# A decoder on one core: tails of layer norms on GpSimd, batches without a loop, the chain's state in PSUM

## The chip, the cores and the metric

One core of a Trainium2 chip runs the whole kernel. The metric is device time in microseconds (us), from the launch's start to its end, and less is better. Engines are named TensorE (PE), VectorE (DVE), ScalarE (ACT), GpSimd (POOL) and SyncE (SP, which only issues transfers). PE, ACT and DVE reach SBUF and PSUM; in this kernel GpSimd works on SBUF alone.

## The reference

A decoder of two layers on x of 8 batches x 256 positions x 256 features, six blocks in all. Behind each block comes the same layer norm of the sum:

```python
def _layernorm(x, axis=-1, eps=1e-05):
    m = jnp.mean(x, axis=axis, keepdims=True)
    v = jnp.var(x, axis=axis, keepdims=True)
    return (x - m) / jnp.sqrt(v + eps)

x = _layernorm(x + _L0_attn_ref(...))    # selective scan: h = (1 + A dt) h + B dt x, 16 states
x = _layernorm(x + _L0_xattn_ref(...))   # a recurrence over the positions:
#   inp = retained @ Wi.T + bi; gate = sigmoid(inp @ Wg.T + bg)
#   state = tanh((gate * state + (1 - gate) * inp) @ A.T + inp @ Bm.T); out = state @ Wo.T + bo
x = _layernorm(x + _L0_ffn_ref(...))     # quantised gate/up/down, 256 -> 1024 -> 256
x = _layernorm(x + _L1_attn_ref(...))    # its own layer norm, 16 heads, causal, 8 batches
x = _layernorm(x + _L1_xattn_ref(...))   # its own layer norm, 16 heads of 64, over the context
x = _layernorm(x + _L1_ffn_ref(...))     # 4 experts
```

## The kernel before

**Front (0 to about 970 us).** The 256 positions are cut into four chunks of 64 (`NCH = 4`, index s). In chunk s the selective scan runs in 64 steps, each for one of 16 states and one of 4 groups of channels. A step is: GpSimd makes the drive `dbx` (L1738, 128 x 512); ACT makes the decays `abar` in the two banks `gbank` and carries `hstate`; DVE runs two scans (L1211) and multiplies the result by a row of C (`hc`, L1219); PE adds `hc` into four `ybank`s (L1868).

In the same 64 steps of chunks 1 to 3 the recurrence of the chunk before, the *chain*, is woven in, one position per step. DVE forms gate times state twice, in 32 bits as `gsf` (L1191) and in 16 bits as `gs2[:, 0]` (L1192, named gs in rows), and behind `hc` their difference `gs2[:, 1]` (`second_half`, L1185). PE multiplies both by the parts of A into `cbank[u % 2]` (L1827), a matmul of 496 columns (L1836) fills its time between the two, and ACT takes tanh of columns 0 to 15 twice: to `s_cur` (L745) for the next step and to `states` (L747). `gsf`, `s_cur` and `gsc` (named work) lie in SBUF. GpSimd makes drive j once `second_half` of step j - 1 is done (L1733 to L1738). The last chain runs alone after chunk 3 (64 steps, 850 to 945 us).

**Feed-forward (975 to 1108 us), self-attention (1108 to 1478 us), cross-attention (1478 to 1886 us).** Each goes over the 8 batches with `over_batches`: batch 0, a hardware loop of three turns with two batches each, batch 7. The order on each engine is written out by hand. Attention goes by pairs of heads, p = 0 to 7. In a pair DVE takes the reciprocal of the sums (L1455), scales four pieces of the weights (`a_e` or `x_e`, L1459), takes maxima of a later pair (L1445) and copies one of two transposed heads (`pt`, L1469); PE makes the scores of pair p + 2, transposes the scaled weights (L2068, L2153) and multiplies those of pair p - 1 with the values (L2084; L1767 in cross-attention); ACT takes the exponentials.

What lies beside the pairs is placed by name. DVE does `norm_start` of the next batch's own norm before pair 0 ("early", 0), and `norm_end` of it behind pair 0 ("late", 0), which PE needs in pair 2; `att_bias` of the batch before at ("late", 1), `att_sum` with its `norm_start` at ("late", 2), and its `norm_end` at ("late", 4). In the feed-forward `norm_start` of batch b - 1 stands between the two halves of batch b and `norm_end` behind them.

`norm_start` is two statistics (L1356), two aggregates (L1360) and variance plus epsilon (`lub`, L1362). `norm_end` (L1365 to L1375) is two integer steps that guess the inverse root (L1367, L1368), three Newton steps of three instructions of 128 x 2 (L1370 to L1372), each waiting for the one before, and two scalings of 128 x 256 (L1374).

**Experts (1886 to 2103 us).** Eleven tiles without a loop. The change leaves them as they are.

## Time and profile before

| | us |
|---|---|
| median of 3 runs | 2098.92 (2097.74 to 2101.0) |
| profiled execution, its own time | 2105.51 |
| its span, first to last instruction | 2103.7 |
| busy PE / DVE / ACT / POOL | 1766.2 / 1547.8 / 971.2 / 365.2 |

The mean granted clock of TensorE was 0.888 of full speed. The rest of a page is read like this: busy time says how long an engine had an instruction in work, the idle column of a group says what the engine waited for ahead of it, and the timeline gives start and duration. Small DVE instructions overlap by their fixed parts, so where an engine is full it is the distance from start to start that counts, not the duration.

### The profile page before, as it was taken

The page shows a single profiled execution, that of the slowest core. Times are in us where ns is not written, and L with a number is a line of the kernel's source. Part 1 is how long each engine was busy: PE and PEld are TensorE (multiplying, and loading weights), DVE is VectorE, ACT ScalarE, POOL GpSimd, SP SyncE. Part 2 cuts the span into 40 slices and gives each one's busy share as a digit, 9 for nine tenths or more (in the row PEclk, how much of TensorE's full clock was granted, in tenths as well). Part 3 has the DMA queues.
Part 4 walks back from the last instruction along what each step waited for, and adds up shares of the span by engine and source line. Part 5 has one row for each costly group of instructions (what it writes and reads, how often), then busy time and mean ns, then how long its engine had stood idle before and what let it go on. Part 6 is the DMA issues. An engine that isn't in the chain of part 4 may idle for free.

```text
span 2103.7 us, 43710 instructions
## 1 busy us (share of the span) xinstructions
PE 1766.2 (84%) x12807; PEld 1104.3 (52%) x12838; DVE 1547.8 (74%) x4762; ACT 971.2 (46%) x3251; POOL 365.2 (17%) x302
## 2 busy tenths in 40 slices
PE   7999999989998998584656887888698888985995
PEld 3555455545544554462334555555466665654884
DVE  5899599779968995337885677777567676752786
ACT  4666366446644662123552554454355454531231
POOL 1454055315522551000000000000000000020111
PEclk9999999999999999556776898887899999997998
DMA  6554122112211220105800000000011111113320
GB/s 243 154 150 136 42 51 60 31 53 64 63 34 28 62 61 1 70 1 176 170 0 1 1 2 0 1 0 1 0 41 41 41 40 40 41 36 125 109 80 9
DMA packets 55878, 118.75 MB, mean 56 GB/s; under 512 B 9358, under 2 KB 23567, under 8 KB 51024
## 3 DMA queue, kind: packets, MB, share of 16 engines
q1 hardware_dynamic: 53936, 113.19, 17.9%
q0 software_dynamic: 1824, 4.21, 0.6%
q8 instruction: 47, 0.77, 0.1%
q14 instruction: 71, 0.58, 0.1%
HBM read 84.83 MB, written 31.24 MB: 55 GB/s over the span
## 4 chain that ended last, share of the span: by engine, by line
PE 63%; DVE 24%; issue 8%; ACT 4%; DMA 1%; DVEq 1%; SPq 1%; POOL 0%; ACTq 0%; POOLq 0%
PE gbank L1767 21%; PE ybank L1868 11%; PE cbank L1827 8%; PE cbank L1767 6%; PE ybank L1767 4%; PE cbank L2153 2%; PE cbank L2068 2%; PE cbank L1836 2%; DVE x_e L1459 2%; PE cbank L1820 2%; DVE a_e L1459 1%; PE gbank L2084 1%; DVE x_nm L1445 1%; PE ybank L2056 1%; DVE a_nm L1445 1%
## 5 line engine op out<-in xcount | busy, mean ns | idle before, releaser
L1738 POOL TENSOR_TENSOR dbx<-um,bc 128x512 f32<-128x512 f32 x256 | 326.9, 1277 | 469.4 <-DVEq L1124 199.7
L1211 DVE TENSOR_TENSOR_SCAN scan_out<-gbank,dbx 128x260 f32<-128x260 f32 x512 | 326.7, 677 | 7.1 <-DVE ctxT L1157 3.6
L1868 PE MATMUL ybank<-scan_out,ident 128*128 128x512 f32 x512 | 286.1, 641 | 1.9 <-DVE scan_out L1219 1.8
L1827 PEld LDWEIGHTS cbank<-gs,a_part 128*128 128x128 bf16 x5120 | 163.5, 98 | 219.2 <-DVE gs L1192 158.2
L723 ACT ACTIVATE gbank<-ee,a_coef 128x256 f32<-128x256 f32 x512 | 244.0, 476 | 52.2 <-DVE scan_out L1211 30.4
L1827 PE MATMUL cbank<-gs,a_part 128*128 128x8 f16 x5120 | 200.4, 168 | 28.7 <-DVE gs L1192 26.5
L1750 POOL DMA_INDIRECT moved<-x_row,r_desti x16 | 16.0, 997 | 1095.4 <-issue 1068.4
L1219 DVE TENSOR_TENSOR scan_out<-scan_out,bc 128x512 f32<-128x512 f32 x256 | 174.7, 683 | 11.5 <-PE ybank L1868 9.9
L745 ACT ACTIVATE s_cur<-cbank 128x16 f32<-128x16 f32 x256 | 47.1, 184 | 211.7 <-PE cbank L1827 211.7
L883 ACT ACTIVATE x_e<-ybank,x_nm 128x256 f32<-128x256 f32 x256 | 117.9, 484 | 4.1 <-ACT x_xnT L905 2.1
L2153 PE MATMUL cbank<-ident,x_e 128*128 128x128 f32 x512 | 78.2, 302 | 46.3 <-DVE x_e L1459 46.3
L2068 PE MATMUL cbank<-ident,a_e 128*128 128x128 f32 x384 | 70.7, 331 | 50.2 <-DVE a_e L1459 50.2
L883 ACT ACTIVATE a_e<-ybank,a_nm 128x128 f32<-128x128 f32 (+1 forms) x256 | 103.9, 424 | 7.4 <-DVE a_nm L1445 5.2
L1445 DVE TENSOR_REDUCE x_nm<-ybank 128x2 f32<-128x512 f32 x128 | 82.0, 682 | 34.3 <-PE ybank L2142 34.3
L1191 DVE TENSOR_TENSOR gsf<-work,s_cur 128x16 f32<-128x16 f32 x256 | 59.2, 231 | 63.6 <-ACT s_cur L745 51.1
L2153 PEld LDWEIGHTS cbank<-ident,x_e 128*128 128x128 f32 x512 | 62.5, 153 | 66.1 <-issue 52.3
L1868 PEld LDWEIGHTS ybank<-scan_out,ident 128*128 128x128 f32 x512 | 83.1, 192 | 25.0 <-issue 14.8
L1820 PE MATMUL cbank<-pparts,identb 128*128 (+1 forms) x768 | 80.2, 179 | 16.8 <-DVEq L1320 10.4
L1445 DVE TENSOR_REDUCE a_nm<-ybank 128x1 f32<-128x128 f32 (+1 forms) x256 | 73.1, 348 | 22.7 <-PE ybank L2059 22.5
L2068 PEld LDWEIGHTS cbank<-ident,a_e 128*128 128x128 f32 x384 | 53.3, 169 | 65.6 <-issue 48.9
L897 ACT ACTIVATE x_pt<-cbank 128x512 f32<-128x512 f32 x64 | 38.4, 600 | 104.6 <-PE cbank L2153 104.5
L1820 PEld LDWEIGHTS cbank<-pparts,identb 128*128 128x128 bf16 x768 | 62.0, 102 | 37.3 <-issue 19.1
(290 smaller groups left out, 3547.8 us busy)
## 6 DMA issues: line engine op xcount, KB each, us to landing
bc<-bcd SPq DMA_DIRECT2D x64, 512.0 KB, 4.9
kv_d<-x2c SPq DMA_DIRECT2D x64, 256.0 KB, 2.1
w<-in_w SPq DMA_DIRECT2D x11, 1024.0 KB, 4.7
moved<-empty SPq DMA_DIRECT2D x1, 8995.0 KB, 54.4
x_kT<-kv_d SPq DMA_DIRECT2D x8, 1024.0 KB, 5.3
x_v<-kv_d SPq DMA_DIRECT2D x8, 1024.0 KB, 7.3
m_xs<-moved SPq DMA_DIRECT2D x11, 257.0 KB, 3.2
xTc<-in_xT SPq DMA_DIRECT2D x4, 512.0 KB, 4.6
```

The lines of the kernel that those rows point to most:

```text
L723: act.activation(abar[h][:, :, 1:], btc(ee[:, u % 4, :])[:, 4 * h:4 * h + 4, :], ACT.Identity, scale=a_coef[:, bass.ds(j, 1)], bias=1.0).t ...
L883: ins = act.activation(w["e"][:, n % 4, lo:hi], banks[n % 4][:, lo:hi], ACT.Exp, bias=w["nm"][:, n, h:h + 1], accum_out=w["sm"][:, n, h:h ...
L1211: dve.tensor_tensor_scan(hh[:, u % 2, q].rearrange("p b t -> p (b t)"), abar[h][:, :, :].rearrange("p b t -> p (b t)"), dbx[:, u % 2, q].r ...
L1219: dve.tensor_tensor(btc(hc[:, u % 2, :]), hh[:, u % 2, :, 1:], btc(bc[:, u // 4, 1, :]), ALU.mult).then_inc(hc_ready, 1)
L1445: ins = dve.tensor_reduce(out, scores, AX.X, ALU.max, negate=True)
L1738: pool.tensor_tensor(dbx[:, u % 2, :, 1:], btc(um[:, u % 4, :]), btc(bc[:, u // 4, 0, :]), ALU.mult).then_inc(drive_done, 1)
L1767: ins = pe.matmul(out, lhs, rhs, start=start and q == 0, stop=stop and q == n - 1, skip_group_check=skip)
L1820: pe.matmul(cbank[u % 2][:, 0:16], identb[:, :], pparts[:, bass.ds(j, 1), q, :].rearrange("p o c -> p (o c)"), start=q == 0, stop=False, s ...
L1827: ins = pe.matmul(cbank[u % 2][:, m * B:(m + 1) * B], a_parts[a][:, k, m * P:(m + 1) * P], gs2[:, g, k * B:(k + 1) * B], start=False, stop ...
L1868: pe.matmul(ybank[u % 4][:, :], ident[:, :], hc[:, u % 2, :], start=False, stop=True, skip_group_check=True).then_inc(hc_used, 1)
L2068: ins = pe.transpose(banks[4 + n % 2][:, c], w["e"][:, n % 4, c], ident[:, :])
L2153: ins = pe.transpose(banks[4 + n % 2][:, kt * S + h * P:kt * S + (h + 1) * P], w["e"][:, n % 4, h * S + kt * P:h * S + (kt + 1) * P], iden ...
```

## The change

1. **Chain.** In chunks 1 to 3 ACT writes the state into columns 16 to 31 of the chain's own bank, and DVE writes the 32-bit product into columns 32 to 47, so `s_cur` and `gsf` in SBUF are used only at the first and last step and in the last, lone chain. DVE makes the 16-bit product first and the 32-bit one second, and waits for the second tanh (`st_copied`) instead of the first. PE starts on the 16-bit product alone. The filler matmul shrinks from 496 to 448 columns.
2. **Drive.** GpSimd makes drive j in all chunks once `hc` of step j - 2 is done; it no longer waits for `second_half` of step j - 1.
3. **Norms.** In the feed-forward for batches 0 to 6, in self- and cross-attention for the own norm of batches 1 to 7 and the closing norm of batches 0 to 6 (7 + 14 + 14 = 35 norms), the two integer steps move into `norm_start`, and GpSimd does the Newton steps (four instructions each, twelve in all) and the two scalings. DVE waits for it (`norms_over`) before the next norm's `norm_start` and before `att_bias`.
4. **Loops.** `over_batches` writes all eight batches out on ACT, DVE and PE; the three loops on each of them are gone. SP keeps its loop.

```diff
-def over_batches(eng, body, own=None, per=0):
-    body(Batch(0), True, False)
-    with eng.Fori(0, B // 2 - 1) as j:
...
+def over_batches(body):
+    for b in range(B):
+        body(Batch(b), b == 0, b == B - 1)
...
-                            act.activation(s_cur[:, u % 2, :], cbank[u % 2][:, 0:16], ACT.Tanh,
-                                           scale=1.0 / GSC).then_inc(tanh_done, 1)
+                            kept = s_cur[:, u % 2, :] if s == NCH or (last and u == 7) else cbank[u % 2][:, 16:32]
+                            act.activation(kept, cbank[u % 2][:, 0:16], ACT.Tanh, scale=1.0 / GSC).then_inc(tanh_done, 1)
...
+                def product_of(u):
+                    return gsf[:, :] if s == NCH else cbank[(u + 1) % 2][:, 32:48]
...
-                    dve.wait_ge(gs_first, tt + 1)
-                    dve.tensor_tensor(gs2[:, 1, :], gsf[:, :], gs2[:, 0, :], ALU.subtract).then_inc(gs_ready, 1)
+                    dve.wait_ge(gs_whole, tt + 1)
+                    dve.tensor_tensor(gs2[:, 1, :], product_of(u), gs2[:, 0, :], ALU.subtract).then_inc(gs_ready, 1)
...
-                    dve.wait_ge(tanh_done, 64 * (s - 1) + j + 1)
+                    if first or s == NCH:
+                        dve.wait_ge(tanh_done, 64 * (s - 1) + j + 1)
+                        state = s_cur[:, (u + 1) % 2, :]
+                    else:
+                        dve.wait_ge(st_copied, 64 * (s - 1) + j + 2)
+                        state = cbank[(u + 1) % 2][:, 16:32]
...
-                    dve.tensor_tensor(gsf[:, :], g, s_cur[:, (u + 1) % 2, :], ALU.mult)
-                    dve.tensor_tensor(gs2[:, 0, :], g, s_cur[:, (u + 1) % 2, :], ALU.mult).then_inc(gs_first, 1)
+                    dve.tensor_tensor(gs2[:, 0, :], g, state, ALU.mult).then_inc(gs_first, 1)
+                    dve.tensor_tensor(product_of(u), g, state, ALU.mult).then_inc(gs_whole, 1)
...
+                link(dve.tensor_scalar(lub[:, :], mvb[:, :, 1], eps, None, ALU.add))
                 link(dve.tensor_scalar(l2b[:, :].bitcast(I32), lub[:, :].bitcast(I32), 1, None, ALU.logical_shift_right))
                 link(dve.tensor_scalar(l1b[:, :].bitcast(I32), l2b[:, :].bitcast(I32), -1.0, ROOT, ALU.mult, ALU.add))
+                if shared:
+                    dve.sem_inc(ln_seeded, 1)
+                    tails += 1
...
                         if (when, p) == ("early", 0):
-                            norm_start(both(nxt), 1e-6)
-                        if (when, p) == ("late", 0):
-                            norm_end(halves(w["xn"]), both(nxt))
-                            dve.sem_inc(a_xn, 1)
+                            norms_over()
+                            norm_start(both(nxt), 1e-6, True)
...
                         if (when, p) == ("late", 2):
-                            att_sum(prev, 0.1)
-                        if (when, p) == ("late", 4):
-                            norm_end(both(prev), halves(resb))
+                            att_sum(prev, 0.1, True)
...
-                        if s:
-                            pool.wait_ge(gs_ready, 64 * (s - 1) + j + 1)
-                        else:
-                            pool.wait_ge(hc_ready, j + 4)
+                        pool.wait_ge(hc_ready, 64 * s + j + 4)
...
+                pool.wait_ge(ln_seeded, seeded)
+                root = l1b
+                for _ in range(3):
+                    link(pool.tensor_tensor(l2p[:, :], root[:, :], root[:, :], ALU.mult))
+                    link(pool.tensor_tensor(l2p[:, :], l2p[:, :], lub[:, :], ALU.mult))
+                    link(pool.tensor_scalar(l2p[:, :], l2p[:, :], -0.5, 1.5, ALU.mult, ALU.add))
+                    link(pool.tensor_tensor(l1p[:, :], l2p[:, :], root[:, :], ALU.mult))
+                    root = l1p
+                for h in range(2):
+                    own.did(pool.tensor_scalar(dst[h], src[h], mvb[:, h, 0:1], l1p[:, h:h + 1], ALU.subtract, ALU.mult))
```

DVE in a scan step of chunk 1. Before, the two products read `work` (the gates) and `s_cur`:

```order
L1191 TENSOR_TENSOR gsf<-work,s_cur 128x16
L1192 TENSOR_TENSOR gs<-work,s_cur 128x16
L1219 TENSOR_TENSOR scan_out<-scan_out,bc 128x512
L1185 TENSOR_TENSOR gs<-gsf,gs 128x16
L1211 SCALAR_TENSOR_TENSOR scan_out<-gbank,dbx 128x260 x2
```

The same step now:

```order
L1198 TENSOR_TENSOR gs<-work,cbank 128x16
L1199 TENSOR_TENSOR cbank<-work,cbank 128x16
L1226 TENSOR_TENSOR scan_out<-scan_out,bc 128x512
L1187 TENSOR_TENSOR gs<-cbank,gs 128x16
L1218 SCALAR_TENSOR_TENSOR scan_out<-gbank,dbx 128x260 x2
```

The count is the same; the two products have changed places and each of the three small ones now has one operand in PSUM.

DVE in self-attention, the closing norm at ("late", 4), before (rows of the three Newton steps that repeat are left out):

```order
L1469 COPY a_pt<-cbank 128x384
L1367 TENSOR_SCALAR l2b<-lub 128x2
L1368 TENSOR_SCALAR l1b<-l2b 128x2
L1370 TENSOR_TENSOR l2b<-l1b 128x2
L1371 SCALAR_TENSOR_TENSOR l2b<-l2b,lub 128x2
L1372 SCALAR_TENSOR_TENSOR l1b<-l2b,l1b 128x2
...
L1374 TENSOR_SCALAR x_row<-resb,mvb,l1b 128x256 x2
L1455 RECIPROCAL a_rr<-a_sm 128x4
```

The place ahead of pair 0, now:

```order
L1366 BN_STATS stats<-x_row 128x6 x2
L1370 BN_AGGR mvb<-stats 128x2 x2
L1372 TENSOR_SCALAR lub<-mvb 128x2
L1373 TENSOR_SCALAR l2b<-lub 128x2
L1374 TENSOR_SCALAR l1b<-l2b 128x2
L1471 RECIPROCAL a_rr<-a_sm 128x4
```

Between a copy of `pt` and the next reciprocal nothing of a norm stands any more at ("late", 0) and ("late", 4); the two integer steps have moved ahead, in front of the reciprocal of pair 0 and of pair 3.

GpSimd, where it went from the last drive to a transfer before, has 35 such tails now (the first of them):

```order
L1769 TENSOR_TENSOR l2p<-l1b 128x2
L1770 TENSOR_TENSOR l2p<-l2p,lub 128x2
L1771 TENSOR_SCALAR l2p<-l2p 128x2
L1772 TENSOR_TENSOR l1p<-l2p,l1b 128x2
...
L1775 TENSOR_SCALAR x_row<-resb,mvb,l1p 128x256 x2
```

The four small ones stand three times; `l2p` and `l1p` are GpSimd's own tiles, and the DVE reuses `mvb`, `lub` and `l1b` only after the tail.

## Rows read from the trace of the kernel before

**Rows 1.** Busy us (count) of PE, PEld, DVE, ACT, POOL; granted clock: both attention stages.

```profile
1108.00:1478.00 370.00, 297.75 (x1888) 192.11 (x1888) 259.75 (x1022) 173.54 (x664) 0.00 (x0) 0.83 0.00 1
1478.00:1886.00 408.00, 344.37 (x2124) 241.70 (x2125) 271.07 (x845) 204.01 (x665) 10.63 (x11) 0.94 0.09 35
```

**Rows 2.** Timeline of one step in the second chunk: GpSimd and VectorE (start, duration).

```profile
322.01 1.27 POOL L1738 TENSOR_TENSOR dbx<-um,bc 128x512 f32<-128x512 f32 x1 [0.88 <-DVE gs L1185]
...
323.05 0.26 DVE L1191 TENSOR_TENSOR gsf<-work,s_cur 128x16 f32<-128x16 f32 x1
323.23 0.16 DVE L1192 TENSOR_TENSOR gs<-work,s_cur 128x16 f16<-128x16 f32 x1
323.32 0.68 DVE L1219 TENSOR_TENSOR scan_out<-scan_out,bc 128x512 f32<-128x512 f32 x1
...
323.92 0.16 DVE L1185 TENSOR_TENSOR gs<-gsf,gs 128x16 f16<-128x16 f32 x1
```

**Rows 3.** The same step: TensorE's weight loads of the chain and what they waited for.

```profile
323.45 0.37 PEld L1827 LDWEIGHTS cbank<-gs,a_part 128*128 128x128 bf16 x12 [0.69 <-DVE gs L1192]
...
324.13 0.27 PEld L1827 LDWEIGHTS cbank<-gs,a_part 128*128 128x128 bf16 x8 [0.30 <-DVE gs L1185]
```

**Rows 4.** Timeline of one step of the last chain stretch, VectorE.

```profile
882.09 0.17 DVE L1191 TENSOR_TENSOR gsf<-work,s_cur 128x16 f32<-128x16 f32 x1 [0.53 <-ACT s_cur L745]
882.18 0.17 DVE L1192 TENSOR_TENSOR gs<-work,s_cur 128x16 f16<-128x16 f32 x1
```

**Rows 5.** Timeline of the feed-forward stage, VectorE.

```profile
977.83 1.54 DVE L1403 SCALAR_TENSOR_TENSOR f_hv<-ybank,qv,f_sg 128x512 f32<-128x512 f32 x2 [4.29 <-PE ybank L1767]
...
992.32 1.41 DVE L1403 SCALAR_TENSOR_TENSOR f_hv<-ybank,qv,f_sg 128x512 f32<-128x512 f32 x2 [4.04 <-PE ybank L1767]
...
1005.21 0.16 DVE L1367 TENSOR_SCALAR l2b<-lub 128x2 int32<-128x2 int32 x1
...
1007.37 0.74 DVE L1374 TENSOR_SCALAR x_row<-resb,mvb,l1b 128x256 f32 x2
1008.24 1.41 DVE L1403 SCALAR_TENSOR_TENSOR f_hv<-ybank,qv,f_sg 128x512 f32<-128x512 f32 x2
```

**Rows 6.** Timeline of the first attention stage, TensorE, one batch.

```profile
1209.98 0.93 PE L2068 MATMUL cbank<-ident,a_e 128*128 128x128 f32 x6 [0.94 <-DVE a_e L1459]
...
1217.55 1.54 PE L2068 MATMUL cbank<-ident,a_e 128*128 128x128 f32 x6 [2.04 <-DVE a_e L1459]
...
1227.87 1.54 PE L2068 MATMUL cbank<-ident,a_e 128*128 128x128 f32 x6 [2.90 <-DVE a_e L1459]
1229.33 1.49 PE L2084 MATMUL gbank<-a_pt,a_vm 128*32 128x256 f32 x8
```

**Rows 7.** Busy time by stretch: two batches of each attention stage, project to project.

```profile
1195.51:1236.54 41.03, 33.87 (x237) 22.06 (x237) 32.00 (x128) 21.63 (x83) 0.00 (x0) 0.92 0.00 1
1236.54:1280.71 44.17, 36.16 (x237) 23.21 (x237) 32.19 (x128) 21.75 (x83) 0.00 (x0) 0.85 0.00 1
1613.12:1664.18 51.06, 43.53 (x260) 30.59 (x261) 33.74 (x105) 24.93 (x82) 0.00 (x0) 0.93 0.11 42
1664.18:1712.20 48.02, 41.81 (x260) 29.66 (x261) 33.54 (x105) 24.92 (x82) 0.00 (x0) 0.96 0.12 44
```

**Rows 8.** Timeline of the second attention stage, TensorE.

```profile
1627.52 1.10 PE L2153 MATMUL cbank<-ident,x_e 128*128 128x128 f32 x8 [0.72 <-DVE x_e L1459]
...
1630.64 1.09 PE L2153 MATMUL cbank<-ident,x_e 128*128 128x128 f32 x8
...
1647.28 1.88 PE L2153 MATMUL cbank<-ident,x_e 128*128 128x128 f32 x8 [1.92 <-DVE x_e L1459]
```

**Rows 9.** Timeline of VectorE while GpSimd issues indirect transfers.

```profile
1866.72 0.99 DVE L1374 TENSOR_SCALAR x_row<-resb,mvb,l1b 128x256 f32<-128x256 f32 x2
```

**Rows 10.** Groups of instructions, GpSimd: count, busy us, mean ns, idle before.

```profile
L1738 POOL TENSOR_TENSOR dbx<-um,bc 128x512 f32<-128x512 f32 x256 | 326.9, 1277 | 469.4 <-DVEq L1124 199.7 <-DVE gs L1185 192.1 <-DVE scan_out L1219 67.6
...
L1726 POOL IOTA empty<- 128x1 int32 x1 | 0.1, 119 | 0.0
```

More of the change, by code:

```diff
@@ L966, in _ @@
             exps(b0, 0)
-            over_batches(act, a_body, own, per=16)
+            over_batches(a_body)
             a_sums(Batch(B - 1), 1)
@@ L1009, in _ @@
             exps(b0, 0)
-            over_batches(act, x_body, own, per=4)
+            over_batches(x_body)
             x_sums(Batch(B - 1), 3)
@@ L1361, in norm_start, with norms_over, norm_end @@
                 own.wait()
-                own.did(dve.tensor_scalar(lub[:, :], mvb[:, :, 1], eps, None, ALU.add))
-            def norm_end(dst, src):
-                own.wait()
+                link(dve.tensor_scalar(lub[:, :], mvb[:, :, 1], eps, None, ALU.add))
                 link(dve.tensor_scalar(l2b[:, :].bitcast(I32), lub[:, :].bitcast(I32), 1, None, ALU.logical_shift_right))
                 link(dve.tensor_scalar(l1b[:, :].bitcast(I32), l2b[:, :].bitcast(I32), -1.0, ROOT, ALU.mult, ALU.add))
+                if shared:
+                    dve.sem_inc(ln_seeded, 1)
+                    tails += 1
+            def norms_over():
+                if tails:
+                    dve.wait_ge(ln_done, tails)
+            def norm_end(dst, src):
                 for _ in range(3):
@@ L1427, in ffn @@
                 if not first:
-                    ffn_sum(b.near(-1))
+                    ffn_sum(b.near(-1), True)
                 ffn_hidden(b, 1)
-                if not first:
-                    norm_end(both(b.near(-1)), halves(resb))
             ffn_in(Batch(0))
-            over_batches(dve, ffn, own, per=72)
+            over_batches(ffn)
             b0, b7 = Batch(0), Batch(B - 1)
-            ffn_sum(b7)
+            ffn_sum(b7, False)
             norm_end(both(b7), halves(resb))
@@ L1638, in _ @@
             top(b0, 1)
-            over_batches(dve, x_body, own, per=96)
+            over_batches(x_body)
             att_bias(b7, "b_out2")
-            att_sum(b7, tg[:, :])
+            att_sum(b7, tg[:, :], False)
             w = m_b
```

93 lines of the change are left out of this document (61 added, 32 removed).

## The prediction

> **What bounds the kernel now.** I read the page's busy shares, then busy time by stretch, and in each stretch the timeline, to see which wait ends last there.
>
> In the scan steps of chunks 1 to 3 VectorE is full. GpSimd's drive shows the period: 1.27 us of work and 0.88 of waiting, 2.15 a step [rows 2]. VectorE's part is seen from start to start: 0.18 from `gsf` to the 16-bit product, 0.09 on to `hc`, 0.60 to `second_half`, and the rest two scans. Both groups of the chain's matmuls wait for VectorE, 0.69 and 0.30 us [rows 3], so TensorE follows. `gsf` is odd: it lasts 0.26 us and ends at 323.31, just behind the drive, which ends at 323.28 [rows 2]. In the lone chain, with GpSimd idle, the same instruction lasts 0.17 and the next starts 0.09 behind it [rows 4]. So `gsf`, which reads two tiles in SBUF, stands behind the drive for 0.09 us in each step.
>
> In the feed-forward VectorE is full: one batch took 15.92 us (992.32 to 1008.24), of which the tail of the norm 3.03 (1005.21 to 1008.24) [rows 5].
>
> In the attention stages TensorE has most to do, 297.75 of 370 and 344.37 of 408 us [rows 1], but it stops in each batch because VectorE, at a norm, is late with scaled weights: 0.94, 2.04 and 2.90 us in one batch of self-attention [rows 6], 0.72 and 1.92 in cross-attention [rows 8]. Behind the longer stops it runs at a lower clock: the same six transposes last 1.54 us instead of 0.93 [rows 6], eight 1.88 instead of 1.09 [rows 8]; the mean granted clock was 0.83 in the first stage and 0.94 in the second [rows 1].
>
> **The change part by part.**
>
> *Scan steps.* The first product now reads one tile in SBUF and one in PSUM, so I expect no wait behind the drive: 0.18 becomes 0.09. The drive starts one small instruction earlier, and at 1.27 us just ends as `hc`, the one step instruction left with two SBUF operands, wants to start; some steps will lose a little there. 0.08 x 192 = 15 us. No row shows a small VectorE instruction that writes PSUM, or ScalarE writing the state there. From below I take 0.09 x 192 = 17 us of gain; from above that the three PSUM operands cost back the 0.09, so nothing; I take the near end, since the scans read `gbank` in PSUM and follow at the same distances. The wait for the second tanh hides behind the scans. The shorter filler is covered by the 0.30 us wait [rows 3]. TensorE's other work has only a few hundredths of a microsecond of slack a step, so less than 0.08 may be seen.
>
> *Lone chain.* The 16-bit product goes first; TensorE starts one start-to-start distance earlier, 0.09 us [rows 4], and its twenty matmuls run without a gap before and so set the end. 0.09 x 64 = 6 us.
>
> *Feed-forward.* Of the 3.03 us, 0.40 (two integer steps of 0.2) move into `norm_start`: VectorE saves 2.6 a batch. But batch 0, which had no norm, still took 14.49 us (977.83 to 992.32) with 4.04 of waiting for TensorE [rows 5]: the ring through quantising, transposing and the next gate product holds it. So only 15.92 - 14.49 = 1.4 us a batch, less 0.1 for a GpSimd that blocks a scaling here and there: 1.3 x 7 = 9, and 1 more from the loop: 10. If TensorE's clock stayed up it would be up to 2.6 x 7 = 18.
>
> *Self-attention.* Two tails of 2.6 us leave VectorE in each batch. What it is worth is read from TensorE's stops: 0.94 and 2.90 go, and with the long one a slow spell of 0.6 on the transposes and as much on the next product (1.49 for eight matmuls, [rows 6]); 5.1 in all. The stop of 2.04 comes from `norm_start` and stays, 0.4 longer. That is 4.7 a batch, taken for seven batches: 33. The loop's way back costs 44.17 - 41.03 = 3.1 us [rows 7] and is passed twice; for leaving it I take 2 more, between nothing and another 3.1: 8. Together 41.
>
> *Cross-attention.* The stops of 0.72 and 1.92 go [rows 8], and the slow spell with 0.8 on the transposes (1.88 against 1.09 [rows 8]) and, by the same ratio, 0.8 on the product behind; less 0.4 for the longer `norm_start`: 3.8 x 7 = 27. The loop: 51.06 - 48.02 = 3.0 [rows 7], twice, 6. Together 33.
>
> *GpSimd's tail.* It has twelve small steps and two scalings. Bounds for a small step: 0.12 us (an `iota` of one column) and 1.27 (the drive of 512 columns) [rows 10]. Taking the drive's time as a fixed part plus one that grows with the columns, 0.2 to 0.3 with its wait is my estimate, near the low row, because two columns are nearer to one than to 512; a scaling is at most half a drive, 0.6. So the tail is 12 x 0.25 + 1.2 = 4.2 us (2.7 to 16.4). In self-attention `att_bias`, which now waits for it, stands two pairs of heads behind, about 8 us (two eighths of the 33.87 us that TensorE is busy in a batch [rows 7]); queued behind that wait are the scaled weights of pair 2. In cross-attention the room is about 10 us (two eighths of 41.81 [rows 7]). The tail is hidden.
>
> *Blocking.* Scalings on VectorE get in GpSimd's way and it in theirs. While GpSimd issued transfers, a pair of scalings lasted 0.99 us [rows 9] against 0.74 undisturbed [rows 5]. I take 0.6 us for each of the 28 tails in attention, 17 us in all; bounds 0 and 1.7 us.
>
> The Trainium skill ("SBUF — State Buffer", Who interferes with whom) calls the pair of ports that VectorE shares with GpSimd an exclusive lock, held for a whole instruction, and names `tensor_scalar` in a two-port mode as one that wants it. By that rule each of the fourteen instructions of a tail could hold up a scaling of weights for its own whole length; the row of 0.99 agrees in kind, and shows a quarter of a microsecond.
>
> **The sum.** 15 + 6 + 10 + 41 + 33 - 17 = 88 us. Against the profiled execution's own 2105.5 that is 2017.5. It was 6.6 us above the median of the runs shown, so for the median 2098.9 - 88 = 2011.
>
> **Rivals.**
>
> *Blocking eats the gain* of the norms in attention: 1.7 us per tail instead of 0.6, 28 x 1.1 = 31 us more: 2042. For it: each pair of heads has four scalings on VectorE. Against: a small step holds the port only for a moment.
>
> *The clock comes up.* With the long stops gone TensorE stays fast in self-attention (0.83 before [rows 1]) and in the feed-forward: about 8 us more there and 15 to 20 here: 1985.
>
> *TensorE or ScalarE bounds attention at once.* Only the loops, the scan and the feed-forward count, and half of the stops come back elsewhere: 88 - 35 = 53 gained, 2046. The stops were measured on TensorE itself, which speaks against it.
>
> *GpSimd's tail is late.* A small step near the drive's 1.27 makes the tail 16.4 us. Then each `att_bias` waits 16.4 - 8 = 8.4 us in self-attention and 6 in cross-attention, 7 x 14.4 = 101: more than all is given back, 2011 + 101 = 2112, slower than before. The point from which it decides is a tail of 15.3 us, 1.2 us a small step; from 8 us on (0.6 a step) it begins to cost.
>
> *The change doesn't do what it says*: PSUM operands bring no speed and the written-out batches wait for their instructions as the loop did at its way back. The scan's 15 and the loops' 15 us fall away: 2041. The experts and the last batch of each stage are written out already and show no such stops.
>
> **How the numbers follow.** Forecast 0.48; clock comes up 0.17; blocking 0.13; bound at once 0.08; does not do what it says 0.08; late tail 0.05, near 2112; the last 0.01 is for an unseen wait. The range is 1973 to 2055: the low end is 2011 less 17 (no blocking), 8 (feed-forward in full) and 13 of the clock; the high end takes 31 for blocking and 13 of the scan. A measurement of this kernel tells 0.2% from no change. Faster by more than that is 0.94, within it 0.02, slower 0.04.
>
> **What would show each step right or wrong.** In the scan the first product lasts 0.16 or 0.17 us while the drive runs, and the drive's work and waiting add up to 2.07; if it is still 2.15, that step is wrong. The lone chain's distance per step falls by 0.09. The feed-forward takes 14.5 us a batch. TensorE's stops of 0.94 and 2.90 are gone and the batch takes 36 to 37 us in self-attention and 44 to 45 in cross-attention; DVE shows no wait for GpSimd ahead of `att_bias`. A tail on GpSimd lasts 4 to 5 us. The prediction fails if such a wait stands there, if scaled weights last clearly longer than before, or if new stops of equal size stand elsewhere on TensorE.

## The result and the profile after

The changed kernel took 1990.67 us (median of 4 runs, 1988.59 to 1995.96), beside 2099.96 for the kernel before (4 runs, 2097.74 to 2107.16): a ratio of 0.948, 95% interval 0.945 to 0.951. It is 109 us faster; 88 were forecast. The profiled execution took 1988.85 us with a span of 1987.1, against 2105.51 and 2103.7.

To see where the 116.6 us between the two spans went I cut each trace at the first start of the same transposes on TensorE: of `f_xq` (feed-forward), `a_xn` (self-attention), `x_xn` (cross-attention) and `m_xs` (experts). In self-attention and cross-attention that start lies some 6 us behind the borders used in [rows 1].

| us | front | feed-forward | self-attention | cross-attention | experts |
|---|---|---|---|---|---|
| before | 973.9 | 140.4 | 369.3 | 437.0 | 183.1 |
| after | 951.3 | 129.5 | 324.4 | 398.8 | 183.1 |
| gain | 22.6 | 10.9 | 44.9 | 38.2 | 0.0 |
| forecast | 21 | 10 | 41 | 33 | 0 |

The forecast then took 17 off for blocking, and no such loss shows. Windows of the changed kernel by these marks (length, busy time of PE, PEld, DVE, ACT, POOL with counts, granted clock, DMA), last chain, feed-forward, self-attention, cross-attention:

```profile
840.40:922.70 82.30, 75.82 (x1512) 53.00 (x1512) 36.95 (x215) 18.54 (x126) 0.00 (x0) 0.50 0.00 0
951.31:1080.84 129.53, 74.02 (x417) 39.05 (x417) 103.68 (x285) 67.46 (x96) 34.53 (x98) 0.79 0.54 134
1080.84:1405.25 324.41, 281.26 (x1889) 183.88 (x1889) 232.34 (x864) 172.68 (x664) 72.10 (x196) 0.86 0.00 1
1405.25:1804.00 398.75, 343.67 (x2168) 241.94 (x2168) 251.49 (x729) 204.88 (x667) 85.30 (x212) 0.95 0.12 45
```

Beside [rows 1] TensorE's busy time is smaller at the same number of matmuls: 281 instead of 298 us in self-attention. That part of the gain is clock: 0.86 instead of 0.83.

**The scan step.** Timeline of the changed kernel, the same place as [rows 2] and [rows 3]; start and duration, in brackets the wait ahead:

```profile
322.30 1.27 POOL L1745 TENSOR_TENSOR dbx<-um,bc 128x512 f32<-128x512 f32 x1 [0.76 <-DVE scan_out L1226]
...
323.41 0.15 DVE L1198 TENSOR_TENSOR gs<-work,cbank 128x16 f16<-128x16 f32 x1
323.47 0.17 DVE L1199 TENSOR_TENSOR cbank<-work,cbank 128x16 f32<-128x16 f32 x1
323.55 0.69 DVE L1226 TENSOR_TENSOR scan_out<-scan_out,bc 128x512 f32<-128x512 f32 x1
323.61 0.53 PEld L1878 LDWEIGHTS cbank<-gs,a_part 128*128 128x128 bf16 x12 [0.48 <-DVE gs L1198]
...
324.15 0.17 DVE L1187 TENSOR_TENSOR gs<-cbank,gs 128x16 f16<-128x16 f32 x1
...
324.38 0.27 PEld L1878 LDWEIGHTS cbank<-gs,a_part 128*128 128x128 bf16 x8 [0.21 <-DVE gs L1187]
```

The drive's work and wait add up to 2.03 instead of 2.15. From the first product to the next start it is 0.06 instead of 0.18 us; the rest of the step is unchanged (0.08, 0.60 and the scans). The drive still ends (323.57) behind the start of the first product, which no longer cares.

**A tail on GpSimd.** Timeline of GpSimd in one batch of self-attention, the first two and the last small steps and the scalings:

```profile
1191.09 0.19 POOL L1769 TENSOR_TENSOR l2p<-l1b 128x2 f32<-128x2 f32 x1 [8.47 <-DVEq L1376]
1191.37 0.20 POOL L1770 TENSOR_TENSOR l2p<-l2p,lub 128x2 f32<-128x2 f32 x1
...
1194.46 0.20 POOL L1772 TENSOR_TENSOR l1p<-l2p,l1p 128x2 f32<-128x2 f32 x1
1194.76 2.54 POOL L1775 TENSOR_SCALAR x_row<-resb,mvb,l1p 128x256 f32<-128x256 f32 x2
```

A small step takes 0.28 us from start to start, and a scaling 1.27, as much as a drive of twice the columns: a tail of 6.2 us.

**The attention stages.** TensorE's stops in that batch (compare [rows 6]), the GpSimd tail of the own norm, and VectorE's wait ahead of `att_bias`:

```profile
1186.57 1.00 PE L2119 MATMUL cbank<-ident,a_e 128*128 128x128 f32 x6 [0.20 <-DVE a_e L1475]
...
1210.53 1.46 PE L2119 MATMUL cbank<-ident,a_e 128*128 128x128 f32 x6 [1.87 <-DVE a_e L1475]
...
1215.29 1.01 PE L2119 MATMUL cbank<-ident,a_e 128*128 128x128 f32 x6 [0.36 <-DVE a_e L1475]
```

```profile
1214.46 0.19 POOL L1769 TENSOR_TENSOR l2p<-l1b 128x2 f32<-128x2 f32 x1 [17.16 <-DVEq L1376]
...
1218.06 2.58 POOL L1775 TENSOR_SCALAR a_xn<-x_row,mvb,l1p 128x256 f32<-128x256 f32 x2
...
1221.68 0.76 DVE L1493 TENSOR_TENSOR resb<-gbank,rows 128x256 f32<-128x256 f32 x2 [1.81 <-PE gbank L1818]
```

The stops of 0.94 and 2.90 are gone. The one of 2.04 stays at 1.87; ahead of it VectorE prepares the values of the next batch (`a_gt` and `a_vm`, 1207.52 to 1209.49). `norm_start` of the own norm comes only behind it (1212.50), ahead of the stop of 0.36, which was 0.27 before. VectorE around the stop of 2.04 (TensorE goes on at 1217.55) in the kernel before:

```profile
1215.82 0.61 DVE L1509 TENSOR_SCALAR a_vm<-a_vm,a_gt 128x256 f32<-128x256 f32 x2 [0.16 <-DVE a_vm L1504]
1216.66 0.18 DVE L1455 RECIPROCAL a_rr<-a_sm 128x4 f32<-128x4 f32 x1 [0.23 <-DVE a_vm L1509]
...
1219.60 0.74 DVE L1356 BATCH_NORM_STATS2 stats<-x_row 128x6 f32 x2
```

`att_bias` waits for TensorE's product and not for GpSimd, but only just: the tail ends at 1220.64, `att_bias` starts at 1221.68. The room (from the tail's start to `att_bias`) was 7.2 us and the tail took 6.2. In cross-attention two stops of a batch are left, one behind `norm_start` and one behind `att_bias`:

```profile
1549.53 1.18 PE L2204 MATMUL cbank<-ident,x_e 128*128 128x128 f32 x8 [1.57 <-DVE x_e L1475]
...
1564.29 1.18 PE L2204 MATMUL cbank<-ident,x_e 128*128 128x128 f32 x8 [1.18 <-DVE x_e L1475]
```

They are not those of [rows 8]. The batch of [rows 8] holds the loop's way back; one without it had 0.71, 1.10, 3.17 and 0.99 us before, of which these are the two in the middle, behind `norm_start` and behind the own norm's tail:

```profile
1689.09 1.11 PE L2153 MATMUL cbank<-ident,x_e 128*128 128x128 f32 x8 [1.10 <-DVE x_e L1459]
...
1695.45 1.96 PE L2153 MATMUL cbank<-ident,x_e 128*128 128x128 f32 x8 [3.17 <-DVE x_e L1459]
```

So the stops at the two tails (0.71 and 3.17) are gone, and the other two grew from 1.10 to 1.57 and from 0.99 to 1.18. They leave no slow clock behind them: eight transposes last 1.18 us, not 1.96.

### The profile page after: what moved, and what is told of

Read it like the earlier page. It is cut to its first block, busy times and chain, and to the rows that moved or that the text cites. A ratio compares the mean times of both kernels' runs of the same rounds, so it can differ in the third digit from the quotient of the medians.

```text
span 1987.1 us, 42103 instructions
## 1 busy us (share of the span) xinstructions
PE 1716.7 (86%) x12838; PEld 1096.0 (55%) x12838; DVE 1462.1 (74%) x4377; ACT 968.2 (49%) x3251; POOL 542.1 (27%) x792
## 4 chain that ended last, share of the span: by engine, by line
PE 62%; DVE 23%; issue 6%; ACT 6%; DVEq 1%; DMA 1%; SPq 1%; ACTq 0%; POOL 0%; POOLq 0%
PE gbank L1818 23%; PE ybank L1919 8%; PE cbank L1818 6%; PE cbank L1878 5%; PE ybank L1818 5%; DVE scan_out L1218 4%; PE cbank L2204 2%; PE cbank L2119 2%; PE gbank L2135 2%; PE ybank L2107 2%; PE ybank L2193 2%; DVE x_nm L1461 1%; DVE x_e L1475 1%; PE cbank L1887 1%; DVE gs L1198 1%
## 5 line engine op out<-in xcount | busy, mean ns | idle before, releaser
L1878 PEld LDWEIGHTS cbank<-gs,a_part 128*128 128x128 bf16 x5120 | 175.7, 99 | 185.5 <-DVE gs L1198 121.2
L1878 PE MATMUL cbank<-gs,a_part 128*128 128x8 f16 x5120 | 199.4, 168 | 24.9 <-DVE gs L1198 17.3
L1769 POOL TENSOR_TENSOR l2p<-l1b 128x2 f32<-128x2 f32 x35 | 6.8, 193 | 753.4 <-DVEq L1376 753.4
L1226 DVE TENSOR_TENSOR scan_out<-scan_out,bc 128x512 f32<-128x512 f32 x256 | 175.4, 685 | 12.6 <-PE ybank L1919 10.9
L1871 PE MATMUL cbank<-pparts,identb 128*128 (+1 forms) x768 | 80.0, 179 | 14.9 <-DVEq L1327 14.9
L2204 PE MATMUL cbank<-ident,x_e 128*128 128x128 f32 x512 | 74.0, 287 | 19.0 <-DVE x_e L1475 19.0
L2119 PE MATMUL cbank<-ident,a_e 128*128 128x128 f32 x384 | 66.4, 315 | 21.5 <-DVE a_e L1475 21.5
L744 ACT ACTIVATE cbank<-cbank 128x16 f32<-128x16 f32 x189 | 31.6, 167 | 106.7 <-PE cbank L1878 106.7
L1818 PE MATMUL ybank<-m_xT,w 128*128 128x256 f32 x352 | 80.4, 387 | 0.7 <-ACT m_xT L1020 0.7
L2204 PEld LDWEIGHTS cbank<-ident,x_e 128*128 128x128 f32 x512 | 56.5, 143 | 41.7 <-DVE x_e L1475 34.9
L1818 PE MATMUL gbank<-w_o,m_hT 128*128 128x256 f32 x352 | 77.9, 379 | 0.9 <-ACT m_hT L1027 0.9
L1475 DVE TENSOR_SCALAR x_e<-x_e,x_rr 128x256 f32<-128x256 f32 x256 | 76.7, 363 | 2.3
```

The lines of the kernel that those rows point to most:

```text
L1226: dve.tensor_tensor(btc(hc[:, u % 2, :]), hh[:, u % 2, :, 1:], btc(bc[:, u // 4, 1, :]), ALU.mult).then_inc(hc_ready, 1)
L1818: ins = pe.matmul(out, lhs, rhs, start=start and q == 0, stop=stop and q == n - 1, skip_group_check=skip)
L1871: pe.matmul(cbank[u % 2][:, 0:16], identb[:, :], pparts[:, bass.ds(j, 1), q, :].rearrange("p o c -> p (o c)"), start=q == 0, stop=False, s ...
L1878: ins = pe.matmul(cbank[u % 2][:, m * B:(m + 1) * B], a_parts[a][:, k, m * P:(m + 1) * P], gs2[:, g, k * B:(k + 1) * B], start=False, stop ...
L2119: ins = pe.transpose(banks[4 + n % 2][:, c], w["e"][:, n % 4, c], ident[:, :])
L2204: ins = pe.transpose(banks[4 + n % 2][:, kt * S + h * P:kt * S + (h + 1) * P], w["e"][:, n % 4, h * S + kt * P:h * S + (kt + 1) * P], iden ...
```

## The parts one by one

**Chain and drive alone.** The kernel before with the diff's first two parts (state, product, order, filler, the drive's wait), nothing else.

> The kernel before with only the parts on the chain and the drive: state and 32-bit product in the chain's PSUM bank, 16-bit product first, the drive waiting for hc of two steps back; loops and norms as before. Theory (the terms of the prediction add up, as the marks of the changed kernel's trace say, whose feed-forward begins 22.6 us earlier): 22 to 23 us faster than before, a scan step of 2.02 to 2.03 us instead of 2.15, nothing changed behind the front. Rival (the front gains from the other parts too, a shorter program for instance): less than 18 us, and the rest appears in the kernel that has only the loops written out.

Measured: 2080.7 us (6 runs), ratio 0.993 (0.989 to 0.996), so 8 to 23 us faster, 14 by the medians, where 22 to 23 were expected. A scan step took 2.02 to 2.03 us. By the trace the front took 956.6 us, 17.3 less than before, the feed-forward 140.4 and self-attention 369.0, as before. That is a little under the rival's 18, but the rest isn't found where the rival puts it: with the loops alone (below) the front took 972.8 us, 1.1 less than before. With chain and loops it took 953.0, so the front is only read to some 4 us.

**Loops alone.**

```diff
-    body(Batch(0), True, False)
-    with eng.Fori(0, B // 2 - 1) as j:
...
+    for b in range(B):
+        body(Batch(b), b == 0, b == B - 1)
```

> The kernel before with the three loops over batches written out on ScalarE, VectorE and TensorE; all norms stay on VectorE in their old places. Theory by the prediction's terms: 3.1 us for each way back (two in each attention stage) and a little for leaving: 8 + 6 + 1 = 15 us faster. Rival (the surplus of 21 us over the forecast lies in the loops: every way in, back and out stops all engines, and TensorE's clock falls behind it): 30 us or more faster, and batch periods of self-attention that are all near 41 us.

Measured: 2085.3 us (10 runs), ratio 0.995 (0.994 to 0.997): 7 to 13 us. The stages took 138.8 (feed-forward), 356.4 (self) and 432.9 us (cross), together 18.7 less than before. From one `a_xn` to the next it was 40.6, 41.2, 40.6, 41.3, 40.6 us in batches 2 to 7, where the kernel before shows 41.0, 44.2, 41.1, 44.2, 43.1: each way back had cost 3 us and leaving the loop 2.5. (In cross-attention a way back had cost 3 us too, and leaving shows nothing.) The windows of the two attention stages:

```profile
1111.56:1467.95 356.39, 290.77 (x1888) 187.85 (x1889) 257.81 (x1018) 172.93 (x664) 0.00 (x0) 0.85 0.00 1
1467.95:1900.80 432.85, 355.94 (x2169) 248.57 (x2170) 277.42 (x883) 204.99 (x667) 15.94 (x16) 0.92 0.11 42
```

TensorE's time without work (length less busy time) fell by 6.0 and 5.5 us against before; the remaining 7 us of self-attention are busy time, that is clock. The rival's 30 us are excluded. (The profiled execution of the kernel before, 2105.5 us, was itself at the long end of its runs, 2086 to 2107, so the stages of that trace hold a few microseconds that its median, 2095 beside these kernels, doesn't.)

**Both.**

> Both of the above, that is the changed kernel with every norm back on VectorE in its old place. Theory: the parts add up, 37 us faster than before if the loops give 15; the norms on GpSimd are then the rest to 109 us, 72, where the prediction had 52 (69 without its blocking term). Rival (loops give 30 or more): 52 faster, norms 57.

Measured: 2057.8 us (4 runs), ratio 0.983 (0.980 to 0.986), 36 us faster (29 to 43), near the 37 expected. But the 37 were added up from larger parts than were measured: by the medians chain and loops alone gave 14 and 10 us. Either some 13 us come only with both, or the parts lie at the upper ends of their intervals (23 and 13); no run tells which. The stages behind the front took 137.3, 354.5 and 429.4 us. What is left to the changed kernel is the norms on GpSimd:

| us | front | feed-forward | self-attention | cross-attention | sum |
|---|---|---|---|---|---|
| chain and loops, less after | 1.7 | 7.8 | 30.1 | 30.6 | 70.2 |
| of it TensorE without work | | | 19.3 | 21.4 | |
| of it TensorE's clock | | | 10.7 | 9.3 | |

So the norms gave 68.5 us behind the front, where the forecast had 9 + 33 + 27 = 69 and took off 17 for blocking. This is their share as the last part added; the norms alone, on the kernel before, were never run.

## Does GpSimd's work get in VectorE's way?

Behind each tail in attention:

```diff
+                for _ in range(4 if seeded > B - 1 else 0):
+                    link(pool.tensor_scalar(junk[:, :], junk[:, :], l1p[:, 0:1], l1p[:, 1:2], ALU.subtract, ALU.mult))
```

> The changed kernel; GpSimd does four more scalings of 128 x 256 into a tile that nobody reads behind each of the 28 tails of the attention stages, 112 in all, some 142 us more of GpSimd's time, and nobody waits for them. Theory (blocking between GpSimd and VectorE is a tenth or two of a microsecond for a scaling and hidden in VectorE's idle time): at most 5 us slower than the changed kernel. Rival (the prediction's term, 0.6 us on the path for a tail with two scalings, holds and something else outweighed it): 112 x 0.3 = 34 us slower.

Measured: 1987.1 us (4 runs), ratio 0.950 (0.946 to 0.953): no slower than the changed kernel. Groups of instructions of this kernel, and the same scaling of weights in the changed one (last row); busy us, mean ns of one:

```profile
L1783 POOL TENSOR_SCALAR junk<-junk,l1p 128x256 f32<-128x256 f32 x112 | 139.9, 1249 | 15.9 <-POOL x_row L1777 3.5 <-POOL x_xn L1777 2.0 <-POOL a_xn L1777 2.0
L1476 DVE TENSOR_SCALAR a_e<-a_e,a_rr 128x128 f32<-128x128 f32 (+1 forms) x256 | 69.7, 339 | 2.3
```

```profile
L1475 DVE TENSOR_SCALAR a_e<-a_e,a_rr 128x128 f32<-128x128 f32 (+1 forms) x256 | 66.4, 323 | 2.3
```

140 us more of GpSimd's work cost VectorE 3.3 us on `a_e` and 2.1 on `x_e` (370 instead of 363 ns), and the stages nothing (325.1 and 399.2 us). The prediction's 0.6 us per tail is refuted: `a_e` took 323 ns after and 316 before, `x_e` 363 and 350, which is 5.1 us of VectorE's time for all 28 tails, about 0.2 for each, and another 5.4 us on top cost the stages nothing.

By the rule of the Trainium skill that the prediction weighed ("SBUF — State Buffer", Who interferes with whom) a GpSimd instruction that holds the shared ports stops a two-port scaling for its whole length, 1.25 us here. The rows show less, and they decide: the longest single scaling of `a_e` took 0.56 us, in this trace as in the changed kernel's, against 0.35 before, and the longest of `x_e` 0.60 here and 0.63 in the changed kernel, where most take 0.35. So one scaling was held up for 0.2 to 0.3 us at most, and the longest set of four took 1.44 us instead of 1.01 (`a_e`) and 1.62 instead of 1.14 (`x_e`). Whether these scalings ran in a two-port mode no row tells.

## What freed the scan step

Two things changed at once: the drive starts 0.08 us earlier, and the product has an operand in PSUM. Three kernels separate them.

State and product in SBUF, new wait of the drive:

```diff
-                            kept = s_cur[:, u % 2, :] if s == NCH or (last and u == 7) else cbank[u % 2][:, 16:32]
+                            kept = s_cur[:, u % 2, :]
...
-                    return gsf[:, :] if s == NCH else cbank[(u + 1) % 2][:, 32:48]
+                    return gsf[:, :]
...
-                    if first or s == NCH:
+                    if True:
```

> The changed kernel with the chain's state and 32-bit product back in SBUF (s_cur, gsf) in all steps; the 16-bit product still first and the drive still started by hc of two steps back. In the kernel before, the drive had 0.23 us to run when the first product started and cost it 0.09 (0.18 to the next start instead of 0.09); in the changed kernel it has 0.15 left at that point (it starts 0.08 earlier), so, if a product with two SBUF operands waits for the drive's end and loses what exceeds 0.14, it loses 0.01 here. Theory one (the wait behind the drive is the cause, and the earlier drive alone takes most of it away): a scan step of about 2.06 us, 0.04 x 192 = 7 us slower than the changed kernel. Theory two (only the operand in PSUM frees the product): 2.14 to 2.20 us a step, 23 us or more slower.

Operands in PSUM, old wait of the drive:

```diff
-                        pool.wait_ge(hc_ready, 64 * s + j + 4)
+                        if s:
+                            pool.wait_ge(gs_ready, 64 * (s - 1) + j + 1)
+                        else:
+                            pool.wait_ge(hc_ready, j + 4)
```

> The changed kernel, but the drive of step j waits again for the second half of step j - 1, 0.08 us later than hc of that step. Theory one and two alike let the first product pass, since it has one operand in PSUM; the question is hc, whose two operands lie in SBUF and which would start 0.09 us ahead of the drive's end. Theory one (a VectorE instruction loses only what exceeds 0.14 us): 2.02 to 2.03 us a step, no change. Theory two (hc takes the product's place as the one that waits): 2.11 us a step, 16 us slower than the changed kernel.

And both edits, so that of the chain's change only the order and the shorter filler are left:

> The changed kernel with state and product in SBUF in all steps and with the drive waiting for the second half again; of the chain's change only the order of the two products is left. Theory (two conditions have to meet: a product with both operands in SBUF, and a drive that has more than 0.14 us left to run when it starts): 2.13 to 2.15 us a step, as in the kernel before. Rival (the order of the products or the shorter filler matmul made the step shorter): 2.06 us or less, as with the earlier drive.

Measured, median distance of two drives in chunks 1 to 3:

| us a step | drive waits for `second_half` | drive waits for `hc` |
|---|---|---|
| state and product in SBUF | 2.15 | 2.06 |
| state and product in PSUM | 2.03 | 2.02 |

GpSimd and VectorE with operands in SBUF; first with the drive's new wait, then with the old one:

```profile
320.52 1.26 POOL L1745 TENSOR_TENSOR dbx<-um,bc 128x512 f32<-128x512 f32 x1 [0.80 <-DVE scan_out L1226]
...
321.65 0.17 DVE L1198 TENSOR_TENSOR gs<-work,s_cur 128x16 f16<-128x16 f32 x1
321.74 0.16 DVE L1199 TENSOR_TENSOR gsf<-work,s_cur 128x16 f32<-128x16 f32 x1
```

```profile
321.77 1.27 POOL L1748 TENSOR_TENSOR dbx<-um,bc 128x512 f32<-128x512 f32 x1 [0.89 <-DVE gs L1187]
...
322.81 0.26 DVE L1198 TENSOR_TENSOR gs<-work,s_cur 128x16 f16<-128x16 f32 x1
322.99 0.16 DVE L1199 TENSOR_TENSOR gsf<-work,s_cur 128x16 f32<-128x16 f32 x1
```

With 0.23 us of the drive left (323.04 less 322.81) the product with two operands in SBUF lasts 0.26 and the next starts 0.18 behind it; with 0.13 left it lasts 0.17 and costs 0.09. So the wait behind the drive is real, it is worth 0.09 us, and either edit alone removes it. PSUM brings 0.03 more, since the next instruction follows after 0.06 instead of 0.09; why, no run tells. And `hc`, with two operands in SBUF and 0.09 us of the drive left under the old wait, lost nothing. Theory one held in all three.

The whole times were 2001.3 us (2 runs), 1997.4 (2 runs) and 2021.5 (one run). They don't rank the first two: in self-attention, whose code is the same in all, these kernels took 331.6, 333.3 and 332.1 us where the changed one took 324.4. With the same instructions in it that stage moves by 9 us between these traces, and TensorE's busy time with it (281 to 291 us for the same matmuls), so smaller differences there decide nothing. (One trace of each kernel was taken.) The fronts, 954.1, 951.9 and 969.7 us beside 951.3, agree with the table.

## How long may a tail be?

```diff
                 pool.wait_ge(ln_seeded, seeded)
+                for _ in range(34 if seeded > B - 1 else 0):
+                    link(pool.tensor_tensor(junk[:, 0:2], junk[:, 2:4], junk[:, 2:4], ALU.mult))
```

> The changed kernel with 34 more small GpSimd steps (128 x 2, into a tile nobody reads) ahead of each of the 28 tails of the attention stages, each waiting for the one before: 34 x 0.28 = 9.5 us on the measured 6.2, a tail of 15.7 us. By the prediction's rival a tail of 15.3 us gives all of the gain back: the kernel would be as slow as before, 2095 to 2110. By the changed kernel's trace the room before att_bias is 7.2 us in self-attention and 13.4 in cross-attention, so att_bias stands 8.5 and 2.3 us late in each batch: 7 x 10.8 = 76 us, of which VectorE and TensorE catch up a part in their idle time: 50 to 76 us slower than the changed kernel, 2040 to 2066.

> The changed kernel with 10 more small GpSimd steps ahead of each of the 28 tails in attention: 2.8 us, a tail of 9.0. Measured room before att_bias: 7.2 us in self-attention, 13.4 in cross-attention. Theory (what exceeds the room is paid in full on TensorE, what is under it costs nothing, as with 34 more steps): self-attention 7 x 1.8 = 13 us and a little of slow clock longer, cross-attention the same: 2000 to 2006. Rival (a longer tail costs from the first step on, by blocking or a later own norm): both stages longer.

Measured with 34 more: 2085.2 us (8 runs), ratio 0.993 (0.991 to 0.996), 95 us slower than the changed kernel and above my 2040 to 2066. One batch of self-attention on GpSimd, VectorE and TensorE (L1496 is where VectorE frees the bank behind `att_bias`):

```profile
1196.13 9.67 POOL L1770 TENSOR_TENSOR junk<-junk 128x2 f32<-128x2 f32 x34 [6.89 <-DVEq L1377]
...
1209.24 2.43 POOL L1779 TENSOR_SCALAR a_xn<-x_row,mvb,l1p 128x256 f32<-128x256 f32 x2
```

```profile
1211.83 0.76 DVE L1494 TENSOR_TENSOR resb<-gbank,rows 128x256 f32<-128x256 f32 x2 [10.30 <-POOLq L1781]
```

```profile
1212.79 1.08 PE L2056 MATMUL gbank<-ident,a_xn 128*128 128x128 f32 x4 [8.30 <-DVEq L1496]
1213.66 1.49 PE L2123 MATMUL cbank<-ident,a_e 128*128 128x128 f32 x6
```

The tail takes 15.5 us (1196.13 to 1211.67), `att_bias` waits 10.30 instead of 1.81, and TensorE stands still for 8.30: it needs the bank at once. Self-attention took 388.7 us (64.3 more; 53 of them TensorE without work, 11 clock) and cross-attention 426.3 (27.6 more). With 10 more the whole took 2002.3 us (2 runs), and TensorE waits 1.71 us at that place. Stages:

```profile
1083.50:1415.00 331.50, 274.58 (x1889) 180.97 (x1889) 230.55 (x864) 172.25 (x664) 100.72 (x336) 0.89 0.00 1
1415.00:1813.60 398.60, 342.95 (x2169) 242.02 (x2169) 248.92 (x729) 204.93 (x667) 111.27 (x352) 0.95 0.12 46
```

TensorE's time without work rose by 13.8 us in self-attention (56.9 against 43.1; 13 expected), while cross-attention stayed. What exceeds the room is paid in full as time without work, and what is under it is free. The stage as a whole grew by only 7.1 us, though: TensorE's busy time fell from 281.3 to 274.6, at a clock of 0.89 instead of 0.86. Behind the new stops of 1.71 us a slow stretch follows only two of six. So a further stop doesn't always cost clock. With 34 more it did: behind a stop of 8.30 the six transposes take 1.49 us, and busy time rose by 11 and 8 us. My 34-step expectation failed at "catch up a part": of the 76 us that the rooms gave, 73 appear as TensorE's time without work (53 and 20), and the slower clock comes on top.

## Which stops are left, and a faster kernel

The own norm is started a batch earlier, behind pair 4, where VectorE has idle time:

```diff
-                        if (when, p) == ("early", 0):
+                        if first and (when, p) == ("early", 0):
                             norms_over()
                             norm_start(both(nxt), 1e-6, True)
...
+                    if b.index + 2 < B and (when, p) == ("late", 4):
+                        norms_over()
+                        norm_start(both(b.near(2)), 1e-6, True)
```

The same in cross-attention; GpSimd's tails are listed in the new order.

> The changed kernel with the own norm of a batch started one batch earlier: norm_start of batch b + 2 behind pair 4 of batch b, where VectorE has 2.1 to 3.6 us of idle time in the pairs around it, instead of batch b + 1 ahead of pair 0; GpSimd's tails stand in the new order. Theory (TensorE's last stops, 1.87 and 0.36 us a batch in self-attention, 1.57 in cross-attention, come from the 1.97 us of norm_start ahead of pair 0): 1.5 to 2 us a batch less in each stage, 12 batches: 18 to 24 us faster than the changed kernel, 1964 to 1972. Rival (the stops come from the values in self-attention and only move): 9 us from cross-attention alone, 1981.

Measured: 1980.5 us (4 runs), ratio 0.943 (0.938 to 0.948). Cross-attention took 387.8 us, 11 less, 41.4 instead of 43.3 a batch. Self-attention, 327.0, gained nothing: the stop of 1.87 us stayed. The sum is that of the rival, and so is its mechanism: in self-attention the values hold that stop (only the one of 0.36 went). Next these in two parts, on top of the edit above:

```diff
-                        if (when, p) == ("late", 6):
-                            a_values(nxt)
+                        if (when, p) == ("mid", 5):
+                            a_gates(nxt)
+                        if (when, p) == ("late", 6):
+                            a_scaled(nxt)
```

(`a_gates` is `a_values` up to the two additions of the bias, `a_scaled` its two scalings.)

> The kernel with the early own norm, and in self-attention the values of the next batch in two parts: gate and bias (L1512 to L1524 of the changed kernel) in pair 5 ahead of the copy, where VectorE idles 2.54 us, and only the scaling by the gate (0.8 us) behind pair 6. Theory (the last stop, 1.87 us, is VectorE's 2.1 us of values in a run of pairs where it has no slack): the stop falls to about 0.7, and with less of the slow clock behind it a batch takes 35 to 36 us instead of 37.6: 10 to 15 us faster than the kernel with the early own norm alone. Rival (the lower clock in that stretch doesn't depend on the stop): 1.2 us a batch, 7 us.

Measured: **1955.7 us** (4 runs, 1953.0 to 1959.4), ratio 0.932 (0.930 to 0.935), 35 us faster than the changed kernel and the fastest of all. Self-attention by window, and the stop that was 1.87:

```profile
1081.98:1386.46 304.48, 266.15 (x1889) 174.45 (x1889) 231.19 (x864) 172.81 (x664) 71.78 (x196) 0.91 0.00 1
```

```profile
1235.65 1.50 PE L2143 MATMUL cbank<-ident,a_e 128*128 128x128 f32 x6 [1.26 <-DVE a_e L1475]
```

It is 25 us faster than the kernel with the early own norm, where 10 to 15 were expected: a batch takes 33.3 to 34.3 us instead of 37.6, though the stop fell only to 1.26. Last, the split without the early norm:

> The changed kernel with the values of self-attention in two parts (gate and bias in pair 5 ahead of the copy, the scaling behind pair 6), while the own norm stays ahead of pair 0 as in the changed kernel. With both moves self-attention took 304.5 us, with the early own norm alone 327.0, in the changed kernel 324.4. Theory one (each move takes away a stop of TensorE; the clock stays up only when both are short, so the norm's 1.97 us counts in self-attention too): 312 to 318 us in self-attention, 6 to 12 us faster than the changed kernel as a whole. Theory two (the values alone held the clock down): 304 to 307 us in self-attention, 18 to 20 us faster than the changed kernel as a whole, with cross-attention as in the changed kernel.

Measured: 1988.6 us (4 runs), ratio 0.948 (0.945 to 0.950), self-attention 319.4 us. Both theories are off; one is nearer.

| self-attention, us | stage | TensorE waits for `a_e` | busy | clock |
|---|---|---|---|---|
| changed kernel | 324.4 | 21.5 | 281.3 | 0.86 |
| early own norm | 327.0 | 19.4 | 286.3 | 0.84 |
| values in two parts | 319.4 | 20.5 | 277.6 | 0.88 |
| both | 304.5 | 16.4 | 266.2 | 0.91 |

The two edits don't add up, +3 and -5 alone and -20 together, of which 15 are busy time. The whole times say the same, with four runs each: 10 and 2 us faster alone (the 10 are cross-attention), 35 together. The kernel with the early norm lies within the 324 to 333 us that the unchanged stage shows, the one with both far below it. With the early norm alone TensorE fell to the lower clock in a run of work whose last stop was 0.64 us, 3 us ahead of it, a stop that every batch of all these kernels has:

```profile
1236.28 1.05 PE L1832 MATMUL gbank<-w_ent,a_xnT 128*128 128x1 f32 x8 [0.64 <-ACTq L928]
...
1240.52 1.65 PE L2121 MATMUL ybank<-a_km,a_qT 32*128 32x128 f32 x8
...
1242.51 3.56 PE L1832 MATMUL gbank<-w_v,a_xnT 128*128 128x256 f32 x8
```

In the kernel with both the last product of these rows takes 1.89 us behind the same stop:

```profile
1229.62 1.89 PE L1842 MATMUL gbank<-w_v,a_xnT 128*128 128x256 f32 x8
```

This is where much of the gap lies. The stage has seven such stops of 0.64 us. With the early norm alone a slow stretch of 7 us follows six of them; in the changed kernel one of 3 to 4 us follows six; with the values alone four; with both edits none. What pattern of stops keeps the higher clock isn't settled.

## Why the prediction was right, point by point

- **Scan steps, 15 us: right in size, the mechanism in halves.** From first to last drive the three chunks together became 15.2 us shorter, but by two errors that cancel. A step lost 0.13 us, not 0.08. Over the 61 steps from the third drive of a chunk that would be 7.9 us a chunk; 5.8 were seen in chunk 1 (132.4 to 126.6), since every eighth step took 2.13 and three of the first steps wait 0.62 to 0.75 us for the second tanh, where two had waited 0.44 and 0.76 for the first. So that wait hides behind the scans only from there on. The first product lasts 0.15, near the 0.16 or 0.17 that was asked. The wait behind the drive is shown, but the earlier drive, counted as a side effect, would have removed it alone.
- **Lone chain, 6:** 82.3 instead of 87.1 us, 4.8.
- **Feed-forward, 10:** 10.9, of which the norms gave 7.8. Where VectorE is still full a batch takes 13.7 to 13.9 us, less than the 14.5 that I read from batch 0 as the ring's floor: TensorE was at the lower clock there (four gate products in 1.91 us, 1.03 elsewhere). Two batches still wait 0.7 to 0.9 us for the gate products and take 14.5 and 14.9. Two successive batches of the changed kernel on VectorE (compare [rows 5]):

```profile
978.35 1.41 DVE L1420 SCALAR_TENSOR_TENSOR f_hv<-ybank,qv,f_sg 128x512 f32<-128x512 f32 x2 [0.22 <-DVE l1b L1374]
...
992.23 1.41 DVE L1420 SCALAR_TENSOR_TENSOR f_hv<-ybank,qv,f_sg 128x512 f32<-128x512 f32 x2 [0.22 <-DVE l1b L1374]
```

- **Self-attention, 41:** 44.9. The norms gave 30.1 and not 33; the loop 13 to 15, not 8, of which 7 are clock. The stop of 2.04 was put down to the wrong work: it is the values', not that of `norm_start`, and the 0.4 a batch charged for a longer `norm_start` was 0.09 (0.27 to 0.36).
- **Cross-attention, 33:** 38.2. The norms gave 30.6 and not 27, and the loop 4 to 9 where I had 6. The 27 were read from a batch with the way back in it, where the own norm's stop is 1.92; without it the stop is 3.17.
- **GpSimd's tail, 4.2 us: this step failed.** The small steps were right (0.28 beside 0.25), a scaling took 1.27 and not at most 0.6: half the columns wasn't half the drive. The tail of 6.2 still fits into the room, which was 7.2 us and not 8. The sum stood on 1 us of margin, not on 4.
- **Blocking, 17: this step failed too** and is nearly the whole miss (109 instead of 88). Its row [rows 9] shows 0.25 us for a pair, and single scalings were held up as long here (0.2 to 0.3 us); but on average it was 0.2 us a tail and not 0.6, and none of it on the path. Sum without it: 105 us, 1994 instead of 2011. That this comes so near the 1991 measured is partly luck: in self-attention the norms gave 3 us less and the loop some 6 more than their terms, in cross-attention the norms 4 more.
- **The rivals.** "The clock comes up" (1985) was the nearest in time, and it came true in part, beside the forecast and not in its place: with the same matmuls TensorE's busy time fell by 16, 11 and 6 us in self-attention, cross-attention and feed-forward, where the forecast had about 9, 11 and none. "The late tail" stayed away, but its price was well judged: at 15.5 us 95 of the 109 us were gone, with a deciding point put at 15.3. Its two rooms erred in opposite ways (7.2 and 13.4 where it had 8 and 10).

## What to carry to other kernels

When small work moves to a slow engine, read the room from the two instructions at its ends in the timeline, and price each kind of instruction by its own row; here it was 1 us from costing. A stop of TensorE can cost the slow clock behind it too (it did behind 8.3 us, and mostly not behind 1.7), and it can pay to split VectorE's side work into pieces that fit its idle gaps. A row of contention gives the size of one hold-up; how often it comes and whether it falls into idle time has to be read separately.
